# GpSimd makes dBx three slots ahead of the scan, in five buffers

## Chip, core and metric

The kernel runs on one core of a Trainium2 chip. The core has five engines with a queue each, which work side by side and wait for each other by semaphores: TensorE (PE in the profile), VectorE (DVE), ScalarE (ACT), GpSimd (POOL), and SyncE (SP), which here starts nearly all DMAs. The metric is device time in microseconds of one execution, and of a kernel the median of its runs.

## What is computed

A selective scan, a layernorm, a gated feed-forward and a second layernorm, over 4 sequences of 512 tokens and 512 channels, with 16 states to a channel:

```python
dt = softplus(einsum('bld,rd->blr', x, x_proj_w)[..., :16] @ dt_proj_w.T + dt_proj_b)
dA  = exp(dt[..., None] * A)                       # A = -exp(A_log)
dBx = dt[..., None] * B[:, :, None, :] * x[..., None]
h   = dA_t * h + dBx_t                             # step by step along the sequence
y   = einsum('bdn,bn->bd', h, C_t) + D * x
x   = layernorm(x + y)
g, u = x @ (gate_wq * gate_scale).T, x @ (up_wq * up_scale).T
x   = layernorm(x + (silu(g) * u) @ (down_wq * down_scale).T)
```

## The kernel before

The 2048 tokens are cut into NU = 8 units of TU = 256 tokens, two to a sequence. Channels lie on the 128 partitions in KC = 4 groups, so a tile of one unit and one state is 128 x 4 x 256, written 128x1024 in the profile.

Work is laid out in **rounds** r = 0 to 9 of NS = 16 **slots** s. In round r, slot s, DVE scans state s of unit r; that is scan j = 16 r + s. The feed-forward of unit r - 1 and the end of unit r - 2 run in the same round beside it. Each engine has its own loop over rounds and slots, written by hand, and works its instructions off in that order; where another engine's result is needed, it waits for a count in a semaphore. No scheduler reorders anything.

For one scan j the parts are:
- ACT makes the decays E[j % 2] = exp(A dt) in PSUM (exps, L500), one slot ahead.
- POOL makes **dBx** = u B, 128x1024, in buffer j % 4 (dBx_of, L693). u_chan = dt x is made once a round (u_of, L705). B comes as broadcast rows, loaded by SP two states at a time into Bb (L308), behind a count of finished dBx. In an odd unit, the second half of a sequence, POOL also adds the carry to the first column (L699).
- DVE scans: h = E h + dBx (scan, L806). It waits for dBx_mul or, in odd units, dBx_sum, and for ACT's dA_ready.
- PE transposes h into PSUM (L368), and DVE adds it, times C, to acc, in two halves (add, L820).
- In even units POOL copies the last column of h to h_last (keep_last, L673), in the slot after the scan. From these, **carries** (L685) makes the carry of the next unit in two parts: states 0 to 11 in slot 13 of the even round, 12 to 15 in slot 1 of the odd one.

dBx_of(j) waits until the scan that used its buffer is done: with four buffers, dBx j waits for scan j - 4. POOL's loop calls dBx_of(j + 2) in slot j, so it works two slots ahead. dBx 0 and 1 of the whole kernel are made by DVE (L937).

At a round's start comes the **layernorm** of the unit just scanned. In slot 0 DVE makes the last two adds, the statistics (L825, L831) and ve and nm (L833, L834). In slot 1 POOL raises ve to the power of -0.5 and multiplies (rstd_1: the pow L709 and nmr L711). ACT normalizes (L538), PE transposes, ACT and DVE split the result (L544, L848) for the feed-forward, and only behind that in its queue ACT makes the decays of slot 2. In POOL's slot 1 rstd_1 stands ahead of dBx_of(j + 2).

At the kernel's start DVE makes scan 0, then apply_consts (L905 to L912): it scales ds_bc, 128x512, us_sb and gs_sb, 128x14 each, and then comes scan 1.

Of the kernel before, what the change touches and what calls it, by code (L numbers as in the profile page):

```python
# [4 lines left out]
P = 128  # L5
BATCH, SEQ, D = 4, 512, 512
KC = D // P
# [95 lines left out]
def build(nc, x_d, xc_d, A_log, Dw, xproj, dtw, dt_b, wg, gs, wu, us, wd, dscale, identity, out):  # L103
    ctx = ExitStack()
    with ctx:
# [52 lines left out]
        nmr2 = sb("nmr2", [P, UC])  # L158

        Bb = sb("Bb", [P, 4, 2, TU])  # L160
        dBx = sb("dBx", [P, 4, KC, TU])
        h = sb("h", [P, 4, KC, TU])
        xh = sb("xh", [P, KC, TU], fp16)
        xl = sb("xl", [P, KC, TU], fp16)
# [503 lines left out]
        def _(pool):  # L668
# [19 lines left out]
            def dBx_of(j):  # L688
                q, n = j // NS, j % NS
                pool.wait_ge(u_set, q + 1)  # L690
                pool.wait_ge(b_in[j // 2 % 4], 16 * (j // 8) + (16 if j // 2 % 4 else 0))
                wait(pool, scan_done, j - 3)
                nc.gpsimd.tensor_tensor(dBx[:, j % 4], u_chan[:, q % 2],  # L693
                                        Bb[:, j // 2 % 4, j % 2:j % 2 + 1, :].to_broadcast([P, KC, TU]), ALU.mult
                                        ).then_inc(dBx_mul, 1)
                if q % 2 == 1:
                    pool.wait_ge(dBx_mul, j - 1)
                    pool.wait_ge(carry_set, q if n < 12 else q + 1)
                    nc.gpsimd.tensor_tensor(dBx[:, j % 4, :, 0], dBx[:, j % 4, :, 0], carry[:, :, n], ALU.add  # L699
                                            ).then_inc(dBx_sum, 1)  # L700

            def u_of(q):
# [56 lines left out]
            for r, scans, ffn, ends, setup in rounds():  # L759
                for s in range(NS if r <= NU else 13):  # L760
                    j = NS * r + s
                    if ffn and scans and s == 1:
                        rstd_1(r - 1)
                    if r == NU and s == 1:
                        rstd_1_last(0)
                        rstd_1_last(1)
                    if j + 2 < NS * NU:
                        dBx_of(j + 2)
                    if 1 <= j <= NS * NU and ((j - 1) // NS) % 2 == 0:
                        keep_last(j - 1)  # L770
                    if ffn and r % 2 == 1 and s == 1 and scans:
                        carries(r, 12, 16)
                    if ends and r <= NU and s in PLUS_AT:
                        plus_x2(r - 2, PLUS_AT[s])
                    if ends and s in RSTD2_AT:
                        rstd_2(r - 2, RSTD2_AT[s])
                    if setup and s == 4:
                        scale_x(r + 1)
                    if scans and ffn and s in PRODUCT_AT:
                        product(r - 1, PRODUCT_AT[s])  # L780
                    if ffn and scans and s in LOW_AT:
                        for p in LOW_AT[s]:
                            low_h(r - 1, p)
                    if r == NU and 5 <= s < 5 + PAIRS:
                        low_h(r - 1, s - 5)
                    if setup and s == 5:
                        u_of(r + 1)
                    if setup and s == 6 and r % 2 == 0:
                        first_product(r + 1)
                    if setup and s == 13 and r % 2 == 0:  # L790
                        carries(r + 1, 0, 12)

        @block.vector
        def _(dve):
            def scan(j):
# [8 lines left out]
                if j >= 4:  # L804
                    wait(dve, hl_set, lasts(j - 4))
                nc.vector.tensor_tensor_scan(h[:, j % 4].rearrange("p k t -> p (k t)"),  # L806
                                             E[:, j % 2].rearrange("p k t -> p (k t)"),
                                             dBx[:, j % 4].rearrange("p k t -> p (k t)"), 0.0,
                                             ALU.mult, ALU.add).then_inc(scan_done, 1)

            def add(j, c):
# [207 lines left out]
```

## Time and profile before

| | us |
|---|---|
| median of 3 runs | 597.19 |
| lowest, highest | 595.59, 598.36 |
| the profiled execution, whole | 598.66 |
| its span in the profile | 596.9 |
| DVE busy | 538.4 (90%) |
| PE busy | 510.9 (86%) |
| POOL busy | 482.6 (81%) |
| ACT busy | 453.6 (76%) |

The profile is of one execution; the 1.8 us between its span and its time lie outside the first and last instruction. Busy shares are means over unlike stages: the first 16 us are loading and set-up, rounds 0 to 7 last from 16 to about 545 us, at about 66.6 us a round from round 2 to round 5, and the last 52 us are the feed-forward of the last unit, in which DVE and POOL do little.

A row of the timeline gives an instruction's start, its duration, engine, line, operation, and what it writes and reads; instructions of one kind in a row are merged (x2). Square brackets hold the idle time of its engine before it, and the engine and line that the profile takes for the releaser. The releaser is inferred from what came last, and may be another one.

### The profile page before, as it was taken

Reading aid. Unit: us, or ns where it says so; the run is one execution under the profiler, and the core shown is the slowest. Engines: PE = TensorE matmul, PEld = TensorE weight load, DVE = VectorE, ACT = ScalarE, POOL = GpSimd, SP = SyncE. Lnnn points to the kernel's source line nnn. Section 1 sums busy time; section 2 is a strip of 40 time slices with the busy share of each in tenths; the row PEclk is TensorE's granted clock in tenths of the full one; section 3 lists DMA queues with packets and bytes.
Section 4 is the critical chain, followed back from the end, with each engine's and each line's share of the span. In section 5 each row is a group of like instructions: output and inputs, shape, how many; then the busy total and the mean of one; then the engine's idle time right before and its main releaser. Section 6 shows DMA issues by size and latency. Waiting matters only on the chain.

```text
span 596.9 us, 10613 instructions
## 1 busy us (share of the span) xinstructions
PE 510.9 (86%) x3535; PEld 381.1 (64%) x3535; DVE 538.4 (90%) x620; ACT 453.6 (76%) x896; POOL 482.6 (81%) x430
## 2 busy tenths in 40 slices
PE   6656689879997999979997999979998889879995
PEld 4444458754786559754786559745786469755872
DVE  3999988799999999999999999999999999998233
ACT  4898967986789948995889948995699648981341
POOL 2898759697999979997999979997999977992140
PEclk9665668999999899999999999999999999989998
DMA  6978212101221112111221012110112101000000
GB/s 207 377 265 314 90 38 88 28 27 36 72 72 54 35 37 77 67 55 36 72 72 63 27 37 72 41 62 22 37 37 72 31 23 37 37 0 1 1 37 36
DMA packets 22921, 41.71 MB, mean 70 GB/s; under 512 B 3265, under 2 KB 7617, under 8 KB 22866
## 3 DMA queue, kind: packets, MB, share of 16 engines
q1 hardware_dynamic: 21776, 40.85, 20.5%
q8 instruction: 29, 0.48, 0.3%
q10 hardware_dynamic: 1090, 0.17, 0.2%
q14 instruction: 26, 0.21, 0.1%
HBM read 36.68 MB, written 4.33 MB: 69 GB/s over the span
## 4 chain that ended last, share of the span: by engine, by line
PE 35%; ACT 33%; issue 14%; DVE 12%; POOL 3%; DMA 2%; SPq 0%; DVEq 0%; ACTq 0%; POOLq 0%
ACT psE L500 14%; PE psF L380 13%; PE psH L368 9%; PE psF L433 5%; DVE acc L820 5%; ACT L500 4%; ACT sg L554 3%; DVE h L806 3%; PE psF L388 2%; ACT sg L561 2%; ACT L561 2%; ACT hp L576 2%; DVE stage L863 2%; PE psF L404 2%; ACT L528 2%
## 5 line engine op out<-in xcount | busy, mean ns | idle before, releaser
L693 POOL TENSOR_TENSOR dBx<-u_chan,Bb 128x1024 f32<-128x1024 f32 x126 | 297.6, 2363 | 8.0 <-DVE h L806 4.1
L806 DVE TENSOR_TENSOR_SCAN h<-psE,dBx 128x1024 f32<-128x1024 f32 x128 | 292.0, 2282 | 9.1 <-issue 5.2
L500 ACT ACTIVATE psE<-dt_chan,A 128x255 f32<-128x255 f32 x512 | 212.1, 466 | 15.5 <-DVE h L806 15.1
L368 PE MATMUL psH<-ident,h 128*128 128x128 f32 x1024 | 155.7, 293 | 41.2 <-DVE acc L820 34.6
L820 DVE SCALAR_TENSOR_TENSOR acc<-psH,C_tok,acc 128x512 f32<-128x512 f32 x240 | 166.8, 735 | 3.5 <-PE psH L368 3.3
L368 PEld LDWEIGHTS psH<-ident,h 128*128 128x128 f32 x1024 | 122.9, 150 | 73.4 <-DVE h L806 45.5
L380 PE MATMUL psF<-xh,wu 128*128 128x256 f16 x448 | 106.0, 281 | 23.7 <-DVE stage L863 15.6
L380 PE MATMUL psF<-xl,wu 128*128 128x256 f16 x448 | 105.7, 280 | 0.0
L433 PE MATMUL psF<-wd,hp 128*128 128x512 f16 x448 | 103.2, 379 | 0.5
L380 PE MATMUL psF<-xh,wg 128*128 128x256 f16 x448 | 100.5, 273 | 2.8 <-ACT sg L554 2.1
L380 PE MATMUL psF<-xl,wg 128*128 128x256 f16 x448 | 100.4, 273 | 0.0
L739 POOL TENSOR_TENSOR hp<-stage,hp 128x512 f16<-128x512 f32 x56 | 64.3, 1160 | 17.3 <-ACT hp L576 17.3
L433 PEld LDWEIGHTS psF<-wd,hp 128*128 128x128 f16 x448 | 43.2, 98 | 47.1 <-POOL hp L739 2.2
L380 PEld LDWEIGHTS psF<-xh,wu 128*128 128x128 f16 x448 | 45.0, 100 | 37.7 <-DVE stage L863 18.3
L554 ACT ACTIVATE sg<-psF,gs_sb 128x256 f32<-128x256 f32 x112 | 46.2, 465 | 21.4 <-PE psF L380 21.3
L380 PEld LDWEIGHTS psF<-xh,wg 128*128 128x128 f16 x448 | 43.8, 98 | 9.8 <-ACT sg L554 4.0
L380 PEld LDWEIGHTS psF<-xl,wu 128*128 128x128 f16 x448 | 45.0, 101 | 6.2
L380 PEld LDWEIGHTS psF<-xl,wg 128*128 128x128 f16 x448 | 43.8, 98 | 5.0
L863 DVE SCALAR_TENSOR_TENSOR stage<-psF,us_sb,sg 128x256 f32<-128x256 f32 x70 | 30.4, 476 | 18.1 <-PE psF L380 18.1
L538 ACT ACTIVATE acc<-acc,nmr,rstd 128x512 f32<-128x512 f32 x16 | 12.3, 807 | 39.5 <-POOL nmr L711 28.2
L576 ACT CAST hp<-stage 128x512 f16<-128x512 f32 x56 | 33.7, 614 | 8.7 <-DVE stage L863 8.7
L734 POOL TENSOR_TENSOR stage<-stage,sg 128x512 f32<-128x512 f32 x21 | 26.6, 1269 | 5.4 <-ACT sg L561 5.4
(106 smaller groups left out, 461.5 us busy)
## 6 DMA issues: line engine op xcount, KB each, us to landing
Bb<-B_rows SPq DMA_DIRECT2D x63, 256.0 KB, 3.2
x_chan<-in_x_chan SPq DMA_DIRECT2D x8, 512.0 KB, 3.9
x_tok<-in_x SPq DMA_DIRECT2D x8, 512.0 KB, 5.3
out_y<-yb SPq DMA_DIRECT2D x16, 256.0 KB, 2.0
stage<-in_wg SPq DMA_DIRECT2D x2, 896.0 KB, 10.0
stage<-in_wu SPq DMA_DIRECT2D x2, 896.0 KB, 9.1
hp<-in_wg SPq DMA_DIRECT2D x2, 896.0 KB, 9.3
hp<-in_wu SPq DMA_DIRECT2D x2, 896.0 KB, 8.5
```

Of the source, the lines that this page charges most:

```text
L368: last = nc.tensor.transpose(H[c][:, k * P:(k + 1) * P], h[:, j % 4, k, c * P:(c + 1) * P], ident[:])
L380: last = nc.tensor.matmul(ps[:, i * TU:(i + 1) * TU], w16[:, k, t * P:(t + 1) * P], part[:, k, :], start=(k == 0 and part is xh), stop=(k ...
L433: last = nc.tensor.matmul(F[bank("down", q, c)][:], hp[:, part, t, c * P:(c + 1) * P], wd16[:, t, :], start=n in (0, 2 * OT), stop=stop)
L500: nc.scalar.activation(E[:, j % 2, k, 1:TU], dt_chan[:, q % 3, k, 1:TU], ACT.Exp, scale=A[:, k, n:n + 1]).then_inc(dA_ready, 1)
L554: nc.scalar.activation(sg[:, t, :], F[f][:, i * TU:(i + 1) * TU], func, scale=gs_sb[:, t:t + 1]).then_inc(g_set, 1)
L576: nc.scalar.copy(hp[:, 0, 2 * p:2 * p + 2, :], hf[:, p]).then_inc(hh_set, 1)
L693: nc.gpsimd.tensor_tensor(dBx[:, j % 4], u_chan[:, q % 2], Bb[:, j // 2 % 4, j % 2:j % 2 + 1, :].to_broadcast([P, KC, TU]), ALU.mult).then ...
L734: nc.gpsimd.tensor_tensor(hf[:, p], hf[:, p], sg[:, 2 * p:2 * p + 2, :], ALU.mult).then_inc(hq_set, 1)
L739: nc.gpsimd.tensor_tensor(hp[:, 1, 2 * p:2 * p + 2, :], hf[:, p], hp[:, 0, 2 * p:2 * p + 2, :], ALU.subtract).then_inc(hl2_set, 1)
L806: nc.vector.tensor_tensor_scan(h[:, j % 4].rearrange("p k t -> p (k t)"), E[:, j % 2].rearrange("p k t -> p (k t)"), dBx[:, j % 4].rearran ...
L820: nc.vector.scalar_tensor_tensor(acc[:, q % 3, c, :], H[c][:], C_tok[:, q % 3, c, n:n + 1], prior, ALU.mult, ALU.add).then_inc(acc_done, 1)
L863: nc.vector.scalar_tensor_tensor(hf[:, p, i, :], F[f][:, i * TU:(i + 1) * TU], us_sb[:, t:t + 1], sg[:, t, :], ALU.mult, ALU.mult).then_in ...
```

## The change

dBx gets five buffers in place of four. POOL calls dBx_of(j + 3) in slot j, and in slot 0 of the kernel dBx_of(2) besides. dBx j now waits for scan j - 5, so the call in slot j waits for the same scan as before, j - 2. rstd_1 moves behind the slot's dBx_of. The first part of carries moves from slot 13 to slot 12, right behind keep_last, since the first dBx of the odd round is now made in slot 13.

```diff
-        dBx = sb("dBx", [P, 4, KC, TU])
+        dBx = sb("dBx", [P, 5, KC, TU])
...
-                wait(pool, scan_done, j - 3)
-                nc.gpsimd.tensor_tensor(dBx[:, j % 4], u_chan[:, q % 2],
+                wait(pool, scan_done, j - 4)
+                nc.gpsimd.tensor_tensor(dBx[:, j % 5], u_chan[:, q % 2],
...
-                    if ffn and scans and s == 1:
-                        rstd_1(r - 1)
                     if r == NU and s == 1:
                         rstd_1_last(0)
                         rstd_1_last(1)
-                    if j + 2 < NS * NU:
-                        dBx_of(j + 2)
+                    if j == 0:
+                        dBx_of(2)
+                    if j + 3 < NS * NU:
+                        dBx_of(j + 3)
+                    if ffn and scans and s == 1:
+                        rstd_1(r - 1)
                     if 1 <= j <= NS * NU and ((j - 1) // NS) % 2 == 0:
                         keep_last(j - 1)
+                    if setup and s == 12 and r % 2 == 0:
+                        carries(r + 1, 0, 12)
...
-                    if setup and s == 13 and r % 2 == 0:
-                        carries(r + 1, 0, 12)
```

The other uses of dBx (the carry sum and the scan) change their buffer index from j % 4 to j % 5 in the same way. The instructions of PE, ACT and SP stand in the same order as before, and those of DVE too.

POOL at the kernel's start, before: x_tok is scaled by D, then come the first dBx and the copies of last columns.

```order
L745 TENSOR_TENSOR x_tok<-x_tok,D 128x1024
L693 TENSOR_TENSOR dBx<-u_chan,Bb 128x1024 x2
L673 TENSOR_SCALAR h_last<-h 128x4
L693 TENSOR_TENSOR dBx<-u_chan,Bb 128x1024
L673 TENSOR_SCALAR h_last<-h 128x4
```

The same place in the changed kernel:

```order
L745 TENSOR_TENSOR x_tok<-x_tok,D 128x1024
L693 TENSOR_TENSOR dBx<-u_chan,Bb 128x1024 x3
L673 TENSOR_SCALAR h_last<-h 128x4
L693 TENSOR_TENSOR dBx<-u_chan,Bb 128x1024
L673 TENSOR_SCALAR h_last<-h 128x4
```

Three dBx now stand in a row ahead of the first copy, where there were two.

POOL from slot 15 of round 0 to slot 2 of round 1, before (L699 is the carry sum of the dBx ahead of it, L709 and L711 are rstd_1, the last L685 is carries of states 12 to 15):

```order
L673 TENSOR_SCALAR h_last<-h 128x4
L709 TENSOR_TENSOR rstd<-ve,neg_half 128x2
L711 TENSOR_TENSOR nmr<-nm,rstd 128x2
L693 TENSOR_TENSOR dBx<-u_chan,Bb 128x1024
L699 TENSOR_TENSOR dBx<-dBx,carry 128x4
L685 TENSOR_TENSOR carry<-h_last,dA 128x4x4
L693 TENSOR_TENSOR dBx<-u_chan,Bb 128x1024
```

The same place in the changed kernel, from the same copy on:

```order
L673 TENSOR_SCALAR h_last<-h 128x4
L693 TENSOR_TENSOR dBx<-u_chan,Bb 128x1024
L699 TENSOR_TENSOR dBx<-dBx,carry 128x4
L709 TENSOR_TENSOR rstd<-ve,neg_half 128x2
L711 TENSOR_TENSOR nmr<-nm,rstd 128x2
L685 TENSOR_TENSOR carry<-h_last,dA 128x4x4
L693 TENSOR_TENSOR dBx<-u_chan,Bb 128x1024
```

The dBx behind the pow was that of state 3 of the round; the one ahead of it now is that of state 4, and that of state 3 was made a slot earlier.

## Rows read from the trace of the kernel before

**Rows 1.** Page, part 1: busy time, share of the span and instructions.

```profile
PE 510.9 (86%) x3535; PEld 381.1 (64%) x3535; DVE 538.4 (90%) x620; ACT 453.6 (76%) x896; POOL 482.6 (81%) x430
```

**Rows 2.** Groups by line, DVE: busy us, mean ns; idle us before, releasers.

```profile
L806 DVE TENSOR_TENSOR_SCAN h<-psE,dBx 128x1024 f32<-128x1024 f32 x128 | 292.0, 2282 | 9.1 <-issue 5.2 <-POOL dBx L699 1.8 <-ACT psE L500 1.5
```

**Rows 3.** Timeline of round 1, slots 1 to 3: DVE, POOL, ACT.

```profile
92.21 2.29 DVE L806 TENSOR_TENSOR_SCAN h<-psE,dBx 128x1024 f32<-128x1024 f32 x1 [1.82 <-POOL dBx L699]
...
81.59 0.21 POOL L699 TENSOR_TENSOR dBx<-dBx,carry 128x4 f32<-128x4 f32 x1
...
91.69 0.21 POOL L699 TENSOR_TENSOR dBx<-dBx,carry 128x4 f32<-128x4 f32 x1
...
90.45 1.67 ACT L500 ACTIVATE psE<-dt_chan,A 128x255 f32<-128x255 f32 x4
```

**Rows 4.** Timeline, POOL: the pow of rounds 2, 3 and 7.

```profile
149.27 0.70 POOL L709 TENSOR_TENSOR rstd<-ve,neg_half 128x2 f32<-128x2 f32 x1 [4.41 <-DVE nm L834]
...
215.87 0.72 POOL L709 TENSOR_TENSOR rstd<-ve,neg_half 128x2 f32<-128x2 f32 x1 [2.88 <-DVE nm L834]
...
481.56 0.72 POOL L709 TENSOR_TENSOR rstd<-ve,neg_half 128x2 f32<-128x2 f32 x1 [2.90 <-DVE nm L834]
```

**Rows 5.** Timeline, POOL: two dBx, and one with sum up to the next.

```profile
15.73 4.66 POOL L693 TENSOR_TENSOR dBx<-u_chan,Bb 128x1024 f32<-128x1024 f32 x2 [3.83 <-DMA Bb<-B_rows]
...
210.15 2.37 POOL L693 TENSOR_TENSOR dBx<-u_chan,Bb 128x1024 f32<-128x1024 f32 x1
...
212.77 0.22 POOL L673 TENSOR_SCALAR h_last<-h 128x4 f32<-128x4 f32 x1
```

**Rows 6.** Timeline, POOL: the copy of slot 3 in rounds 2 and 6.

```profile
159.62 0.23 POOL L673 TENSOR_SCALAR h_last<-h 128x4 f32<-128x4 f32 x1 [0.80 <-DVE h L806]
...
425.31 0.23 POOL L673 TENSOR_SCALAR h_last<-h 128x4 f32<-128x4 f32 x1 [0.16 <-DVE h L806]
```

**Rows 7.** Timeline of round 3's start: DVE, then ACT.

```profile
215.62 0.16 DVE L834 TENSOR_SCALAR nm<-mv 128x2 f32<-128x2 f32 x1
...
223.83 2.29 DVE L806 TENSOR_TENSOR_SCAN h<-psE,dBx 128x1024 f32<-128x1024 f32 x1 [0.54 <-issue]
...
216.90 1.52 ACT L538 ACTIVATE acc<-acc,nmr,rstd 128x512 f32<-128x512 f32 x2 [4.63 <-POOL nmr L711]
...
222.08 1.66 ACT L500 ACTIVATE psE<-dt_chan,A 128x255 f32<-128x255 f32 x4
```

**Rows 8.** Timeline of the start, DVE and POOL; last, L673's group.

```profile
8.16 0.43 DVE L922 TENSOR_SCALAR D<-D 128x512 f32<-128x512 f32 x1 [0.70 <-DMA D<-in_Dw]
...
18.86 1.82 DVE L910 TENSOR_SCALAR ds_bc<-ds_bc,small 128x512 f32<-128x512 f32 x1
20.60 0.22 DVE L911 TENSOR_SCALAR us_sb<-us_sb,small 128x14 f32<-128x14 f32 x1
20.73 0.16 DVE L912 TENSOR_SCALAR gs_sb<-gs_sb 128x14 f32<-128x14 f32 x1
20.93 2.29 DVE L806 TENSOR_TENSOR_SCAN h<-psE,dBx 128x1024 f32<-128x1024 f32 x1
...
20.35 0.41 POOL L673 TENSOR_SCALAR h_last<-h 128x4 f32<-128x4 f32 x1
20.73 2.37 POOL L693 TENSOR_TENSOR dBx<-u_chan,Bb 128x1024 f32<-128x1024 f32 x1
...
L673 POOL TENSOR_SCALAR h_last<-h 128x4 f32<-128x4 f32 x64 | 14.8, 231 | 9.8 <-DVE h L806 9.8
```

**Rows 9.** Line L879 (min/median/max ns, first and last start); a dBx beside it.

```profile
L879 DVE TENSOR_SCALAR ve<-mv x16: 153/154/154, 175.7 to 592.4; 128x1 f32<-128x1 f32 x16
...
173.48 2.38 POOL L693 TENSOR_TENSOR dBx<-u_chan,Bb 128x1024 f32<-128x1024 f32 x1
```

**Rows 10.** Timeline, DVE: the add after scan 1.

```profile
27.08 1.41 DVE L820 SCALAR_TENSOR_TENSOR acc<-psH,C_tok,acc 128x512 f32<-128x512 f32 x2 [0.36 <-PE psH L368]
```

More of the change, by code:

```diff
@@ L698, in dBx_of @@
                     pool.wait_ge(carry_set, q if n < 12 else q + 1)
-                    nc.gpsimd.tensor_tensor(dBx[:, j % 4, :, 0], dBx[:, j % 4, :, 0], carry[:, :, n], ALU.add
+                    nc.gpsimd.tensor_tensor(dBx[:, j % 5, :, 0], dBx[:, j % 5, :, 0], carry[:, :, n], ALU.add
                                             ).then_inc(dBx_sum, 1)
@@ L807, in scan @@
                                              E[:, j % 2].rearrange("p k t -> p (k t)"),
-                                             dBx[:, j % 4].rearrange("p k t -> p (k t)"), 0.0,
+                                             dBx[:, j % 5].rearrange("p k t -> p (k t)"), 0.0,
                                              ALU.mult, ALU.add).then_inc(scan_done, 1)
```

## Prediction

> **What bounds the kernel now.** Read the busy shares first, then where VectorE (DVE) is idle, then which of those gaps GpSimd (POOL) could have caused. DVE is busy 90% of the span and POOL 81% [rows 1], and over 128 scans DVE sat idle before a scan for only 9.1 us in all [rows 2]. From slot 2 on DVE's scans and adds follow each other; what the change can give back is a part of those 9.1 us, and what it can cost is whatever it puts into DVE's row.
>
> The one gap that the profile lays at POOL's door is 1.8 us in round 1. The rows take it away. The scan at 92.21 is that of slot 3 and needs POOL's fourth carry sum of the round, which began at 81.59; the sum at 91.69 is three slots further on and only ended last. What ended just before 92.21 is ScalarE's decay for slot 3, the fourth set of the round: it began at 90.45, took 1.67 us, and ended at 92.12 [rows 3]. So in no round does a scan wait for dBx, and a longer lead alone buys nothing.
>
> **Part 1: the lead of three slots, and the pow behind one more dBx.** No instruction is added or removed. Between two layernorm pows POOL still makes 16 dBx, but the cut lies elsewhere: when the pow of a round comes, dBx 3 and 4 of that round are made too, where before it was dBx 2. Before, POOL stood idle in front of the pow for 4.41 us (round 2), 2.88 us (round 3) and 2.90 us (round 7) [rows 4]; the question is whether what is put there fits.
>
> Prices: two dBx in a row take 4.66 us, so one is 2.33 us; one with its carry sum takes 212.77 - 210.15 = 2.62 us from start to start, so a sum is 0.29 us [rows 5].
>
> One of the two moved dBx doesn't reach the pow's gap. In an even round the copy of the last state in slot 3 waits for the scan of slot 2: POOL sat idle 0.80 us before it in round 2 and 0.16 us in round 6 [rows 6]. The new order comes to the same wait with one dBx more done, since it loses its head start waiting for the scans of slots 0 and 1, and from there the two orders go in step, one dBx apart. In odd rounds the waits for scans in slots 2 to 4 and that for the second layernorm's statistics do the same. So per round one dBx, not two, falls into the idle time.
>
> - Before odd rounds (3, 5, 7) it is one dBx and two carry sums more: 2.33 + 2 x 0.29 = 2.91 us into 2.88 to 2.90 us. The pow is late by 0.01 to 0.03 us.
> - Before even rounds (2, 4, 6) the dBx carries no sum and one sum less lies in the stretch: 2.33 - 0.29 = 2.04 us into 4.41 us in round 2. Not late.
>
> What is late next, if the pow is: the pow follows DVE's last layernorm instruction (215.62, 0.16 us) at once, ScalarE's norm starts at 216.90, and the decay for slot 2, 222.08 to 223.74, is what the scan at 223.83 waits for, with DVE idle 0.54 us [rows 7]. There is no slack in this chain, so a late pow costs its lateness 1:1 in rounds 3 and 5. With the layernorm's two small instructions perhaps touched by the end of a dBx that now runs beside them, I take 0.1 us for all rounds (bounds 0 and 0.6).
>
> The rest of the moves costs nothing, by these covers. The B rows that SyncE loads wait for dBx counts, which now come no later, so loads start no later. carries goes from slot 13 to 12, right behind the copy that it needs. The low halves that POOL makes in slots 13 and 14 come a sum or two later, 0.3 to 0.6 us; TensorE, which reads them, is not what DVE waits for there.
>
> **Part 2: the start.** Here POOL has no idle time to give, and this is the term that I expect to decide. Before, POOL made two dBx (15.73 for 4.66 us, [rows 5]), then a copy of four columns at 20.35, then the next dBx at 20.73. Beside them DVE scaled ds_bc, 128x512, from 18.86 in 1.82 us; the same shape took 0.43 us at 8.16, when POOL was idle [rows 8]. It ended at 20.68, 0.29 us after the second dBx (15.73 + 4.66 = 20.39), and POOL's copy at 20.35 took 0.41 us beside it where its mean over 64 is 0.23 (14.8 us / 64). The two engines held each other up, one at a time. Behind ds_bc, DVE has two more of the kind, 128x14, at 20.60 (0.22 us) and 20.73 (0.16 us), and only then scan 1 at 20.93.
>
> In the new order the copy at 20.35 is a third dBx. ds_bc should still get its turn at the end of the second, as POOL's next instruction was seen to come after it. Then the third dBx takes its turn and the 128x14 instruction, issued at 20.60, stands behind it. Upper row: it is held as ds_bc was, for a dBx (2.37 us, the one at 20.73) in place of the copy: 2.37 - 0.23 = 2.14 us. Lower row: small instructions aren't held. The 128x1 ones of the second layernorm took 153 to 154 ns, all 16 alike, and the first of them, at 175.7, ran beside a dBx (173.48 for 2.38 us) [rows 9], and the second 128x14, at 20.73, took its 0.16 us while a dBx started. That prices it at 0. I take the upper one: the first 128x14 is the nearest row in shape and place, and it ended at 20.82, 0.06 us after the copy that was in its way (20.35 + 0.41 = 20.76), as an instruction does that had to wait for it.
>
> The Trainium skill (SBUF — State Buffer, section Who interferes with whom; VectorE: DVE Perf Modes, section Mode 2×_2P — use both read ports for one tensor) states that a one-source VectorE instruction in SBUF with an even outermost size may read through the port pair that it shares with GpSimd, and that whichever engine comes second is blocked for the other's whole instruction; 14 columns are even. By that rule this term is the upper one and the sum 1.9 us; by the 128x1 rows the term is 0 and the sum 0.1 us. The ds_bc row, 1.82 us in place of 0.43, agrees with the rule; no row here shows it for 14 columns.
>
> Of 2.14 us, 0.36 us is given back at once: DVE waited that long at 27.08 for TensorE, which was busy with work that doesn't hang on the scan [rows 10]. From there the scans follow each other through round 0, and round 1's layernorm starts from the last of them, so the rest stays: 1.78 us.
>
> **Sum.** 1.78 + 0.1 = 1.9 us. On the profiled execution that is 598.66 + 1.9 = 600.6 us; that execution lies 1.5 us above the median of the runs, 597.19 us, and on the median the forecast is **599.1 us**, 0.3% more. A measurement of this kernel can tell about 0.5%, 3 us, from no change, so this counts as the same.
>
> **Rivals.**
> - *Nothing is held at the start.* The 128x14 instructions slip through, as the 128x1 ones do. Then 0.1 us is left: 597.3 us. For it: [rows 9]. Against it: the 0.06 us above. Chance 0.27.
> - *The pow is late for real (the other side).* POOL's early waits don't swallow the first moved dBx, and both stand in front of the pow. Before odd rounds 2 x 2.33 + 2 x 0.29 = 5.24 us meet 2.88 us: 2.36 us late in rounds 3 and 5, perhaps 7; that is 4.7 to 7.1 us, 601.9 to 604.3 us without the start. It decides as soon as POOL waits less than about 2.3 us for scans in a round's first slots. For it: only 0.80 and 0.16 us of such waits show now. Against it: they will be longer, since POOL comes to them a dBx earlier and can't pass a scan that isn't done. Chance 0.05.
> - *A second hold at the start.* ds_bc loses its turn to the third dBx too, or the second 128x14 to the fourth: another 2.3 us, 601.4 us. For it: POOL's dBx follow each other without a gap. Against it: at 20.35 DVE won. Chance 0.07.
> - *The profile's releaser is right after all:* scan 3 of round 1 did wait for a dBx, or the new lead frees something that I don't see. 1.8 us back: 595.4 us. Against it: [rows 3]. Chance 0.03.
>
> **How the numbers follow.** The forecast has 0.58, its rivals 0.27, 0.05, 0.07 and 0.03. The runs before lie between 595.59 and 598.36, so each case is good to 1.4 us either way. The range of 8 in 10 runs from the lower end of the rival without a hold (597.3 - 1.4) to the second hold: 596.0 to 601.5. Slower by over 0.5% (above 600.2) are the late pow, most of the second hold and a small part of the forecast's own spread: 0.16. Faster by over 0.5% (below 594.2): 0.03. The same: 0.81.
>
> **What would show it.** In the profile of the changed kernel: 128x14 near 20.6 with a duration above 2 us, and scan 1 near 23 instead of 20.93 (right), or 0.2 us and 20.9 (the first rival). POOL's idle time before the pow falls to near 0 before rounds 3, 5 and 7 and to about 2 us before 2, 4 and 6, and DVE's gap before the scan of slot 2 stays near 0.54 us; a gap of 2 us or more there is the late pow. DVE's gap in slot 3 of round 1 stays, with dBx long made. I am wrong if the pow moves by more than 0.2 us, or if a DVE gap closes that I have put down to ScalarE.

## The result, and the profile after

The changed kernel takes 598.20 us (median of 20 runs, 595.37 to 601.53) beside 594.12 us for the kernel before (20 runs on the same chip, 592.64 to 598.36). The ratio is 1.0053, with a 95% interval of 1.0035 to 1.0072: half a per cent slower, 3.1 us of 594.12. The forecast was 599.1 us, 1.9 us more than before, in a range of 596.0 to 601.5. The time lies in the range, and the sign is right; the loss is 3.1 us where 1.9 us were worked out.

The profiled execution of the changed kernel took 601.53 us, with a span of 599.7 us; the one of before had 598.66 and 596.9. Each lies at or above the top of the 20 runs of its kernel. First the page of the changed kernel: part 1 (busy us, share, instructions), then the groups of dBx and of the scans (busy us, mean ns; idle us before, releasers), which answer to [rows 1, 2].

```profile
PE 513.5 (86%) x3535; PEld 383.3 (64%) x3535; DVE 540.2 (90%) x620; ACT 453.6 (76%) x896; POOL 483.3 (81%) x430
...
L693 POOL TENSOR_TENSOR dBx<-u_chan,Bb 128x1024 f32<-128x1024 f32 x126 | 297.7, 2367 | 15.9 <-DVE h L808 11.8
L808 DVE TENSOR_TENSOR_SCAN h<-psE,dBx 128x1024 f32<-128x1024 f32 x128 | 291.8, 2280 | 10.3 <-issue 6.5
```

The instructions are the same in number, and the scans take as long as before (2280 ns beside 2282). DVE is 1.8 us busier, although it has nothing new to do, and its idle time before the scans rose from 9.1 to 10.3 us, where a longer lead of dBx could at most have lowered it.

**The start.** The timeline of the changed kernel, POOL, then DVE (start, duration, instruction, idle time before and its releaser); it answers to [rows 5, 8].

```profile
15.09 7.15 POOL L693 TENSOR_TENSOR dBx<-u_chan,Bb 128x1024 f32<-128x1024 f32 x3 [3.83 <-DMA Bb<-B_rows]
...
15.91 2.29 DVE L808 TENSOR_TENSOR_SCAN h<-psE,dBx 128x1024 f32<-128x1024 f32 x1 [0.56 <-ACT psE L500]
...
18.48 1.55 DVE L912 TENSOR_SCALAR ds_bc<-ds_bc,small 128x512 f32<-128x512 f32 x1
19.95 2.32 DVE L913 TENSOR_SCALAR us_sb<-us_sb,small 128x14 f32<-128x14 f32 x1
22.19 0.16 DVE L914 TENSOR_SCALAR gs_sb<-gs_sb 128x14 f32<-128x14 f32 x1
22.38 2.29 DVE L808 TENSOR_TENSOR_SCAN h<-psE,dBx 128x1024 f32<-128x1024 f32 x1
```

Three dBx stand in a row, and the first 128x14 scaling, us_sb, takes 2.32 us where it took 0.22: it begins at 19.95, as the second dBx ends, and is over when the third is, at 22.24 (15.09 + 7.15). Scan 1 comes 6.47 us after scan 0 (22.38 - 15.91), and came 4.64 us after it before (20.93 - 16.29, scan 0 of before began at 16.29): 1.83 us more.

**What came behind it.** The same execution from 25 to 43 us: PE, ACT, then scans 4 and 6 on DVE.

```profile
28.96 1.74 PE L368 MATMUL psH<-ident,h 128*128 128x128 f32 x8 [1.67 <-DVE acc L822]
30.63 3.78 PE L404 MATMUL psF<-dtin,dtw_sb 17*128 17x256 f32 x8
...
32.74 0.58 ACT L522 COPY dt_chan<-psF 128x512 f32<-128x512 f32 x1 [2.08 <-PE psF L404]
34.45 0.58 ACT L522 COPY dt_chan<-psF 128x512 f32<-128x512 f32 x1 [1.12 <-PE psF L404]
...
37.91 1.06 ACT L528 ACTIVATE dt_chan<-dt_chan 128x1024 f32<-128x1024 f32 x1
...
32.89 2.28 DVE L808 TENSOR_TENSOR_SCAN h<-psE,dBx 128x1024 f32<-128x1024 f32 x1
...
42.04 2.29 DVE L808 TENSOR_TENSOR_SCAN h<-psE,dBx 128x1024 f32<-128x1024 f32 x1 [1.44 <-issue]
```

And the kernel before, the same places:

```profile
27.97 1.29 PE L368 MATMUL psH<-ident,h 128*128 128x128 f32 x8 [0.26 <-DVE acc L820]
29.19 1.99 PE L404 MATMUL psF<-dtin,dtw_sb 17*128 17x256 f32 x8
...
31.02 1.06 ACT L522 COPY dt_chan<-psF 128x512 f32<-128x512 f32 x2
...
34.96 1.06 ACT L528 ACTIVATE dt_chan<-dt_chan 128x1024 f32<-128x1024 f32 x1
...
31.90 2.28 DVE L806 TENSOR_TENSOR_SCAN h<-psE,dBx 128x1024 f32<-128x1024 f32 x1
...
39.09 2.29 DVE L806 TENSOR_TENSOR_SCAN h<-psE,dBx 128x1024 f32<-128x1024 f32 x1
```

Read this as a chain. Because scan 1 is late, PE waits 1.67 us (0.26 before) for the add that frees the bank for scan 2's transposes. The eight products behind them (L404, which make dt of round 1) then take 3.78 us where they took 1.99. ACT waits 2.08 and 1.12 us for them with its copies (L522), its softplus comes at 37.91 for 34.96, and behind the softplus stand the decays of scan 6: scan 6 waits 1.44 us and starts at 42.04, not 39.09. In the table of stretches the clock column shows what happened to PE. Changed kernel first, then before, 26 to 31 and 31 to 36 us (stretch, length, busy time and instructions of PE, PEld, DVE, ACT, POOL, granted clock, DMA share, GB/s):

```profile
26.00:31.00 5.00, 3.17 (x19) 2.28 (x18) 5.00 (x4) 4.27 (x9) 3.85 (x3) 0.84 1.02 410
31.00:36.00 5.00, 5.00 (x16) 3.70 (x15) 4.67 (x5) 2.14 (x5) 4.25 (x3) 0.50 1.04 391
```

```profile
26.00:31.00 5.00, 4.71 (x27) 3.33 (x26) 4.64 (x5) 3.88 (x8) 2.79 (x4) 0.95 1.03 417
31.00:36.00 5.00, 2.47 (x14) 1.90 (x14) 5.00 (x6) 4.97 (x9) 4.82 (x3) 0.73 1.04 392
```

From 31 to 36 us the changed kernel's PE ran at 0.50, its lower level of 1.2 GHz, for the whole stretch. Counted from scan 0 to keep out the loads ahead of it, scan 1 is 1.83 us later than before, scan 6 is 3.33 us later (42.04 - 15.91 beside 39.09 - 16.29), and the first scan of round 1 still 3.33 us (81.01 - 15.91 = 65.10 beside 78.06 - 16.29 = 61.77). From there to the end of the span both take the same: 518.7 and 518.8 us. So in these two profiles the whole loss arises between 15 and 43 us.

**The pow.** POOL's pow in rounds 2, 3 and 6 of the changed kernel, with nm, on DVE, that of round 3 waits for; then DVE's scan of slot 2 in rounds 2 and 3; they answer to [rows 4, 7].

```profile
152.22 0.70 POOL L709 TENSOR_TENSOR rstd<-ve,neg_half 128x2 f32<-128x2 f32 x1 [2.36 <-DVE nm L836]
218.62 0.15 DVE L836 TENSOR_SCALAR nm<-mv 128x2 f32<-128x2 f32 x1
218.91 0.73 POOL L709 TENSOR_TENSOR rstd<-ve,neg_half 128x2 f32<-128x2 f32 x1
418.52 0.70 POOL L709 TENSOR_TENSOR rstd<-ve,neg_half 128x2 f32<-128x2 f32 x1 [2.18 <-DVE nm L836]
...
160.19 2.29 DVE L808 TENSOR_TENSOR_SCAN h<-psE,dBx 128x1024 f32<-128x1024 f32 x1 [0.54 <-issue]
226.77 2.29 DVE L808 TENSOR_TENSOR_SCAN h<-psE,dBx 128x1024 f32<-128x1024 f32 x1 [0.53 <-issue]
```

Before even rounds POOL still waits over 2 us for the statistics (4.41 before in round 2), before round 3 no idle time is left (2.88 before), and the scan that depends on the pow has the gap it had, 0.54 us.

### The profile page after: what moved, and what is told of

It is laid out like the page before. It is cut to its first block and busy times, and to the rows that moved or that the text cites. A ratio compares the mean times of both kernels' runs of the same rounds, so it can differ in the third digit from the quotient of the medians.

```text
span 599.7 us, 10613 instructions
## 1 busy us (share of the span) xinstructions
PE 513.5 (86%) x3535; PEld 383.3 (64%) x3535; DVE 540.2 (90%) x620; ACT 453.6 (76%) x896; POOL 483.3 (81%) x430
## 3 DMA queue, kind: packets, MB, share of 16 engines
HBM read 36.68 MB, written 4.33 MB: 68 GB/s over the span
## 5 line engine op out<-in xcount | busy, mean ns | idle before, releaser
L808 DVE TENSOR_TENSOR_SCAN h<-psE,dBx 128x1024 f32<-128x1024 f32 x128 | 291.8, 2280 | 10.3 <-issue 6.5
```

## The experiments

The tables below count from the start of scan 0 in each profile. "Ratio" is against runs of the kernel before on the same chip.

**The start alone.** The kernel before, with a third dBx ahead of the first copy and nothing else of the change:

```diff
-                    if j + 2 < NS * NU:
+                    if j + 2 < NS * NU and j != 2:
                         dBx_of(j + 2)
+                    if j == 1:
+                        dBx_of(4)
```

> The kernel before with one thing of the change: POOL makes the third dBx of the start (that of slot 4) ahead of its first copy of last columns, so that three dBx stand in a row; four buffers and a lead of two slots from slot 3 on. Theory (the whole loss is made at the start: a 128x14 instruction of DVE held for a dBx, then TensorE at its lower clock in slot 3): the first 128x14 takes about 2.3 us, scan 1 starts 6.5 us after scan 0 in place of 4.6, the scan of slot 6 waits over 1 us, and the time is 3 us above that of the kernel before, ratio 1.005. Rival (the moves inside the rounds cost it): ratio 1.000, since none of them is here.

Measured: 597.66 us, ratio 1.0054 (1.0028 to 1.0080). us_sb took 2.32 us, scan 1 came after 6.71 us, the dt products took 3.78 us, scan 6 waited 1.43 us. One dBx in another place, in the old buffers and with the old lead everywhere else, gives the whole loss.

**The rest alone.** The changed kernel with the old order at the start:

```diff
                     if j == 0:
                         dBx_of(2)
-                    if j + 3 < NS * NU:
+                    elif j == 1:
+                        dBx_of(3)
+                        keep_last(0)
+                        dBx_of(4)
+                    elif j + 3 < NS * NU:
                         dBx_of(j + 3)
...
-                    if 1 <= j <= NS * NU and ((j - 1) // NS) % 2 == 0:
+                    if 2 <= j <= NS * NU and ((j - 1) // NS) % 2 == 0:
```

> The changed kernel with its start put back: two dBx, the copy, and then the third dBx as before; five buffers, three slots ahead from slot 2 on, the pow behind the dBx, carries in slot 12. Theory (start alone): no 128x14 above 0.3 us, scan 1 4.6 us after scan 0, ratio 1.000, at most 0.001 off for the pow. Rival (the moves inside the rounds): ratio 1.005 as for the whole change.

Measured: 594.67 us, ratio 1.0016 (0.9989 to 1.0043). Its start, POOL and DVE:

```profile
15.33 4.67 POOL L693 TENSOR_TENSOR dBx<-u_chan,Bb 128x1024 f32<-128x1024 f32 x2 [3.77 <-DMA Bb<-B_rows]
19.96 0.40 POOL L673 TENSOR_SCALAR h_last<-h 128x4 f32<-128x4 f32 x1
...
20.20 0.22 DVE L917 TENSOR_SCALAR us_sb<-us_sb,small 128x14 f32<-128x14 f32 x1
```

us_sb takes 0.22 us again, the dt products 1.99. The lead of three slots, the fifth buffer and the pow behind one more dBx cost nothing that this measurement can tell, and gain nothing.

**A fourth dBx.** The changed kernel with one dBx more ahead of the first copy, to see whether the second 128x14 is held as the first is:

```diff
-                    if j + 3 < NS * NU:
+                    if j + 3 < NS * NU and j != 2:
                         dBx_of(j + 3)
+                    if j == 1:
+                        dBx_of(5)
```

> The changed kernel with a fourth dBx, that of slot 5, also ahead of the first copy of last columns. Theory (DVE and POOL take turns, one instruction each, so each small DVE instruction that finds a dBx waiting ahead of it waits for all of it): now the second 128x14 is held too, about 2.3 us, scan 1 starts about 8.6 us after scan 0, and the time is at least 5 us above the kernel before, ratio 1.008 or more. Rival (only one instruction is ever held, since the two small ones go through together once DVE has its turn): as in the changed kernel, second 128x14 0.16 us, ratio 1.005.

Measured: 600.07 us, ratio 1.0079 (1.0047 to 1.0111), an interval that overlaps the changed kernel's. Its trace shows one hold, not two:

```profile
20.12 2.32 DVE L915 TENSOR_SCALAR us_sb<-us_sb,small 128x14 f32<-128x14 f32 x1
22.35 0.16 DVE L916 TENSOR_SCALAR gs_sb<-gs_sb 128x14 f32<-128x14 f32 x1
```

gs_sb got through in 0.16 us as the third dBx ended, with the fourth in GpSimd's queue. It looks as if one turn of DVE held both small instructions; the trace has no record of turns. My expectation of a second hold missed. The median says little here: of the ten runs four lie from 595.4 to 596.1 us and five from 600.9 to 602.0, and scan 6 came no later than in the changed kernel (25.35 us after scan 0 beside 26.13).

**Is it the clock?** The changed kernel, with five matmuls of zeros on PE in slot 2 of round 0, ahead of the transposes that wait:

```diff
+                    if r == 0 and s == 2:
+                        pe.wait_ge(c_pos, 1)
+                        for i in range(5):
+                            nc.tensor.matmul(F[1][:, 0:TU], warm[:, 0:P], warm[:], start=True, stop=True)
```

> The changed kernel with five idle TensorE products of 128x256 (on zeros, nobody reads them) put into slot 2 of round 0, where TensorE waited 1.7 us for a scan. Theory (1.8 us of the loss is the hold, and 1.5 us is TensorE's lower clock behind that wait, which makes the eight dt products of slot 3 take 3.8 us in place of 2.0 and the scan of slot 6 wait 1.4 us): the clock stays up, the dt products take about 2 us, the wait before the scan of slot 6 falls below 0.4 us, and the ratio to the kernel before falls from 1.005 to about 1.003. Rival (the later 1.5 us come from the shifted loads or from ScalarE's own queue): the wait stays at 1.4 us and the ratio at 1.005.

Measured: 597.60 us, ratio 1.0044 (1.0014 to 1.0074). us_sb, the dt products and scan 6:

```profile
20.06 2.33 DVE L917 TENSOR_SCALAR us_sb<-us_sb,small 128x14 f32<-128x14 f32 x1
...
30.93 1.99 PE L404 MATMUL psF<-dtin,dtw_sb 17*128 17x256 f32 x8
...
40.54 2.29 DVE L812 TENSOR_TENSOR_SCAN h<-psE,dBx 128x1024 f32<-128x1024 f32 x1 [0.47 <-issue]
```

The hold is there in full, but the dt products are back at 1.99 us. Scan 6 comes 23.86 us after scan 0, beside 26.13 in the changed kernel and 22.80 before. Of these 2.27 us less, 0.66 lie ahead of scan 1, which came 5.81 us after scan 0 and not 6.47, because ds_bc was held for less (0.88 us beside 1.55). That leaves about 1.6 us for the clock, an estimate, near the 1.79 us by which the dt products are shorter; it is about half of the 3.33. The wait before scan 6 is 0.47 us, just over the 0.4 that I expected. In the times the interval includes the changed kernel's 1.0053, so the trace alone shows this share.

**Nothing small between the scans.** The three scalings taken from DVE and given to GpSimd in slots 9 and 10 of round 0; once on the changed kernel, once on the kernel before:

```diff
-                dve.wait_ge(c_inv, 1)
-                dve.wait_ge(dsc_in, 16)
-                nc.vector.tensor_scalar(ds_bc[:], ds_bc[:], small[:, 1:2], None, ALU.mult)
-                nc.vector.tensor_scalar(us_sb[:], us_sb[:], small[:, 2:3], 1.0 / X_UP, ALU.mult, ALU.mult)
-                nc.vector.tensor_scalar(gs_sb[:], gs_sb[:], 1.0 / X_UP, None, ALU.mult).then_inc(scales_set, 1)
-                dve.wait_ge(scales_set, 1)
...
+                nc.gpsimd.tensor_tensor(us_sb[:], us_sb[:], small[:, 2:3].to_broadcast([P, OT]), ALU.mult).then_inc(us_set, 1)
...
+                    if r == 0 and s in (9, 10):
+                        scales(s - 9)
```

> The changed kernel, with the three scalings of constants (128x512, 128x14, 128x14) taken from VectorE's place between scans 0 and 1 and given to GpSimd in slots 9 and 10 of round 0, long before TensorE's tiles need them. Theory (the whole loss comes from the 128x14 scaling that the third dBx holds, and from TensorE's wait and lower clock behind it): with nothing small left between scans 0 and 1 there is nothing to hold; scan 1 starts within 4.5 us of scan 0, the dt products of round 1 take 1.99 us again and not 3.78, and the time is that of before or below it: ratio 0.995 to 1.001. Rival (the third dBx costs through its place on GpSimd, by making the first copy and what waits for it late, whatever VectorE does meanwhile): scan 1 is still some 1.8 us late, and the ratio stays at 1.004 to 1.007.

> The kernel before, with the same three scalings given to GpSimd in slots 9 and 10 of round 0: the partner of the run with the changed kernel, for what the scalings cost without a third dBx. They are 1.82 + 0.22 + 0.16 us between scans 0 and 1 in the trace of before. Theory: scan 1 comes up to 2.0 us sooner after scan 0 (2.6 us instead of 4.64), of which something is lost where the next scans wait for the exponentials; ratio 0.996 to 1.000, and the changed kernel with the same edit lies within 0.2% of it. Rival (dBx made one slot further ahead costs wherever the scalings are): the changed kernel with the edit is 0.4% or more above this one.

Measured: 595.73 us and ratio 1.0027 (0.9997 to 1.0057) with the change, 595.67 us and 1.0032 (1.0002 to 1.0062) without it. Where nothing can be held, the two medians are 0.06 us apart, well inside intervals of 0.3% either way. Both ratios lie above what I expected (at most 1.001 and 1.000). In both, scan 1 comes 2.46 us after scan 0, and the dt products take 1.99 us.

But scan 1 being 2.2 us sooner gained nothing. In the kernel before with this edit, scan 6 comes 23.07 us after scan 0 (22.80 in the plain kernel before). PE shows why, from 22 us on:

```profile
22.21 3.65 PE L389 MATMUL psF<-x_chan,xw 128*48 128x256 f32 x8 [1.56 <-DMA x_chan<-in_x_chan]
25.80 1.97 PE L369 MATMUL psH<-ident,h 128*128 128x128 f32 x8
```

Behind scan 0's transposes PE has the products of the next unit's x, which arrives at 22.2 us, and only at 25.80 come the transposes of scan 1. A scan 1 that is done by then is early enough, whether it began at 18.8 or at 20.9 us. Why these two kernels lie about 0.3% above the plain kernel before, with and without the change alike, no profile of them shows; I leave that open.

**Another form of the same scalings.** The changed kernel, its order untouched, each scaling written with two tensors:

```diff
-                nc.vector.tensor_scalar(ds_bc[:], ds_bc[:], small[:, 1:2], None, ALU.mult)
-                nc.vector.tensor_scalar(us_sb[:], us_sb[:], small[:, 2:3], 1.0 / X_UP, ALU.mult, ALU.mult)
+                nc.vector.tensor_tensor(ds_bc[:], ds_bc[:], small[:, 1:2].to_broadcast([P, D]), ALU.mult)
+                nc.vector.scalar_tensor_tensor(us_sb[:], us_sb[:], small[:, 2:3], inv_x[:, 0:1].to_broadcast([P, OT]), ALU.mult, ALU.mult)
...
```

> The changed kernel, its three dBx at the start and VectorE's order untouched; only the form of the three scalings differs: each multiplies two tensors (the second is one column read again and again: the scale itself, or a column that holds 1/2048) instead of one tensor by a scalar. In every trace so far a one-tensor scaling of 128x14 that starts behind another one, while dBx follow each other on GpSimd, takes 2.32 us, and the scans, which read two tensors, run beside the same dBx at 2.29 us as ever. Theory (what is held is the form with one tensor, and nothing else in the start costs): none of the three takes over 0.7 us, scan 1 comes within 3.7 us of scan 0 (6.47 in the changed kernel), the dt products of round 1 take 1.99 us, ratio 0.999 to 1.003, beside 1.0027 with the scalings on GpSimd. Rival (any VectorE instruction of this place waits for the end of a dBx, as the third dBx is in the way of whatever is small): one of the three still takes 1 to 2.4 us, and the ratio stays at 1.005.

Measured: 598.36 us, ratio 1.0058 (1.0026 to 1.0090). POOL and DVE:

```profile
15.61 7.42 POOL L695 TENSOR_TENSOR dBx<-u_chan,Bb 128x1024 f32<-128x1024 f32 x3 [4.17 <-DMA Bb<-B_rows]
...
18.40 2.42 DVE L914 TENSOR_TENSOR ds_bc<-ds_bc,small 128x512 f32<-128x512 f32 x1
20.74 2.31 DVE L916 SCALAR_TENSOR_TENSOR us_sb<-us_sb,small,inv_x 128x14 f32<-128x14 f32 x1
```

My theory fell: the form with two tensors is held just as long, 2.42 and 2.31 us, and the dt products took 3.78 us again. What all the held instructions share is that everything they read and write lies in SBUF. The scans and adds, which read one operand from PSUM, take 2.29 and about 0.7 us beside the same dBx. That this is the reason is argued, not shown: no run gave a held instruction an operand in PSUM, and the 128x1 instructions of [rows 9], in SBUF too, weren't held. (The Trainium skill, SBUF — State Buffer, section Who interferes with whom, says that a VectorE instruction with two inputs in SBUF competes with a GpSimd instruction that reads SBUF, besides the one-input forms that I had cited; this run agrees. I had read only half of the rule into the expectation.)

**The load of x sooner.** The kernel before with that two-tensor form, and x of the next unit loaded ahead of a piece of weights:

```diff
-            load_weights(1)
             load_chan(1)
+            load_weights(1)
```

> The kernel before with the scalings in the same two-tensor form, and the load of x_chan of round 1 issued ahead of the second piece of weights (896 KB) instead of behind it. In all traces TensorE's products of x_chan wait for that load until 21.8 to 22.8 us, and the exponentials of scan 6 wait for what is made of them; so a scan 1 that is 2.1 us sooner (the scalings on GpSimd, kernel before) left scan 6 where it was: 39.41 beside 39.09. Theory (this load is the floor of the start): the products start by 20.8 us, scan 6 at 37.0 to 38.0, and the median is 0.2 to 0.4% below before's: ratio 0.996 to 0.999. Rival (the floor is ACT's queue of conversions and exponentials, or the weights are then late for their conversions): scan 6 stays at 39 or later, ratio 1.000 to 1.004.

Measured: 596.84 us, ratio 1.0033 (1.0001 to 1.0066). PE:

```profile
20.65 3.34 PE L390 MATMUL psF<-x_chan,xw 128*48 128x256 f32 x8
23.92 1.17 PE L370 MATMUL psH<-ident,h 128*128 128x128 f32 x8
...
27.30 1.94 PE L370 MATMUL psH<-ident,h 128*128 128x128 f32 x8 [1.63 <-DVE acc L822]
29.18 3.78 PE L406 MATMUL psF<-dtin,dtw_sb 17*128 17x256 f32 x8
```

The load was the floor of these products: they begin at 20.65 and don't wait. But now PE is ahead of DVE, waits 1.63 us for the add, and pays with 3.78 us for the dt products; scan 6 comes 24.17 us after scan 0, 1.37 later than before. The rival's numbers came (scan 6 past 39 us, a ratio of 1.000 to 1.004), but neither theory had this reason. It is the changed kernel's mechanism without its cause: here PE came too early, there DVE came too late, and the wait in front of the dt products is the same.

**Two more profiles, for the spread.** Runs of one and the same kernel fall into two groups: of the 113 runs of the kernel before in these comparisons, 88 lie from 592.35 to 596.56 us and 25 from 597.19 to 599.04. To see what differs I took the kernel before once more, and a version of it with twelve matmuls of zeros on PE late in round 0, which was also timed:

```diff
+IDLE_AT += ((0, 11), (0, 13), (0, 14), (0, 15))
...
-                        for i in range(4):
+                        for i in range(3 if r < 2 else 4):
```

> The kernel before, with four matmuls of zeros (three in each of the first uses, 128x256, in the bank of PSUM that is free) added on TensorE in slots 11, 13, 14 and 15 of round 0. In the traces round 1 comes in two forms: with a granted clock of 0.62 from 76 to 90 us and dt products of 3.78 us (before, and the changed kernel), or with 0.94 and 1.99 us (the changed kernel without the third dBx at the start); what follows scan 16 is 4 to 6 us shorter in the second form. Theory (the two clusters of times of one and the same kernel, near 593 and near 598 us, are these two forms): with TensorE kept busy ahead of round 1 the second form comes always; the median falls to 592 to 593.5 (ratio 0.995 to 0.998) and the spread of its runs to under 3 us. Rival (the forms are chance, or have another cause): median and spread stay as before's.

> The kernel before, unchanged, for a second profile of it. Its runs fall near 593 us (most) or near 598 (about one in five); the profile at hand is of a 598.66. Theory (the forms of round 1 are the difference): if this run is near 593, its trace has a granted clock of 0.85 or more from 76 to 90 us, dt products of 1.99 us at 84 to 86 us, and scans 17 and 18 at 7.6 and 11.1 us after scan 16 (8.7 and 14.1 in the profile at hand); up to scan 16 the two are alike within 0.5 us. Rival: the 5 us lie somewhere else, and round 1 is alike.

> The kernel before with matmuls of zeros in slots 11, 13, 14 and 15 of round 0, once more, for a second profile of it. Its first profile (593.43 us) has the short form of round 1, but 8 of its 12 runs took 597 to 600 us. Theory (round 1 is the only place with two forms): a run near 598 has the slow dt products at 86 us in spite of the matmuls. Rival (the matmuls made round 1 short always, and what they add to TensorE's load lowers its clock somewhere else): a run near 598 has a short round 1, and a lower clock and longer gaps in a later stretch, which the table of stretches shows. A run near 593 tells nothing.

(The scans that these texts number 17 and 18 are those of slots 2 and 3 of round 1: the first two of the round are one row of the timeline.)

Measured: the version with the matmuls took 597.81 us, ratio 1.0031 (0.9999 to 1.0064), with 8 of 12 runs above 597: neither the lower median nor the narrower spread that I expected. Its two profiles are of 593.43 and 600.06 us. The second profile of the kernel before is of 594.21 us. The stretch of 76 to 90 us of before (first profile), of before again, and of the version with matmuls in its two profiles:

```profile
76.00:90.00 14.00, 11.66 (x43) 8.20 (x42) 12.25 (x16) 8.14 (x16) 9.38 (x10) 0.62 0.16 48
```

```profile
76.00:90.00 14.00, 11.39 (x69) 8.64 (x67) 12.28 (x16) 10.62 (x22) 9.89 (x10) 0.86 0.20 62
```

```profile
76.00:90.00 14.00, 10.48 (x72) 7.85 (x72) 13.33 (x18) 12.19 (x26) 10.11 (x10) 1.00 0.15 40
```

```profile
76.00:90.00 14.00, 10.62 (x43) 7.77 (x42) 12.03 (x15) 8.98 (x18) 10.20 (x10) 0.67 0.23 65
```

Round 1 has several forms, and the clock goes with them. From its first scan to that of slot 4 it takes 18.75 us at 0.62 and 0.67, 15.81 at 0.86, and 14.57 at 1.00. In all fourteen profiles this stretch has one of these lengths within 0.1 us, with the change or without: 18.75 us in five (before, changed, start alone, matmuls in slot 2, and the 600.06), 15.8 us in two (before again, x sooner), 14.58 us in seven. Counted over 14 us from the round's first scan, the clock is 0.59 to 0.61 in the five, 0.88 in the two and 0.98 to 1.00 in the seven, and the dt products of round 1 take 3.78 us in the five and 1.99 us in the others. Before again has the form in between, which I hadn't expected: slots 2 and 3 come 8.81 and 12.31 us after the round's first scan.

From its first scan to that of round 2, round 1 takes 71.1 us in the five, 66.4 or 66.5 in the two, and in the seven 65.3 us, or 65.7 where the scalings are on GpSimd. Between the two profiles of the kernel before that is 4.65 us, and their spans differ by 4.6 (596.9 and 592.3). It is not the only place: between the two profiles of the version with matmuls, with spans of 591.6 and 598.3 us, round 1 differs by 5.8 us, rounds 3, 4 and 6 are 1.1, 0.6 and 0.7 us longer in the longer one, and its round 0 is 1.1 us shorter.

The matmuls late in round 0 raised the clock there (0.83 and 0.87 from 50 to 76 us beside 0.63), but one of the two runs fell to 0.67 right after, so they don't decide it. What does is open. The profiles of before and of the changed kernel that were compared above are both of the 18.75 us form, so this doesn't touch their comparison. It may touch the medians, since the form of the runs without a profile isn't known.

The version with all edits, scalings on GpSimd and matmuls late in round 0 on the changed kernel:

> The changed kernel with both edits: the three scalings on GpSimd in slots 9 and 10 of round 0, and three matmuls of zeros on TensorE in slots 11, 13, 14 and 15 of round 0. Theory: no hold at the start, round 1 always in its short form; 590.5 to 593 us, ratio 0.990 to 0.998. If the dBx one slot further ahead gains anything in rounds 1 to 7, this one lies below the kernel before with the matmuls; by the trace of the changed kernel it gains nothing there, and the two lie within 0.3% but for the scalings' share. Rival (the scalings on GpSimd make its part of round 0 late: 512 elements at GpSimd's speed among copies and dBx): above the kernel before with the matmuls by over 0.3%.

Measured: 598.26 us, ratio 1.0035 (1.0004 to 1.0066), where I expected 0.990 to 0.998. In its profile, of 595.00 us, nothing is held and round 1 has the 14.58 us form, but 7 of its 12 runs lie above 598. No version here is faster than the kernel before.

One of these profiles shows that the hold isn't the change's own. In the version with matmuls at 593.43 us (its start is the old one), the B rows came late and the two dBx with them:

```profile
16.39 4.85 POOL L694 TENSOR_TENSOR dBx<-u_chan,Bb 128x1024 f32<-128x1024 f32 x2 [4.86 <-DMA Bb<-B_rows]
...
18.50 0.54 DVE L911 TENSOR_SCALAR ds_bc<-ds_bc,small 128x512 f32<-128x512 f32 x1
18.95 2.32 DVE L912 TENSOR_SCALAR us_sb<-us_sb,small 128x14 f32<-128x14 f32 x1
```

ds_bc slipped through and us_sb was held for 2.32 us, without a third dBx. Scan 1 came 5.47 us after scan 0, PE didn't wait, and the dt products took 1.99 us. So a scan 1 that is 0.83 us later than before's 4.64 didn't bring the lower clock; scan 6 came 0.62 us later (23.42 beside 22.80).

The start of the profiles side by side (us; the second to last column is PE's wait in front of the transposes ahead of the dt products):

| kernel | scan 0 to scan 1 | scan 0 to scan 6 | PE's wait | dt products |
|---|---|---|---|---|
| before | 4.64 | 22.80 | 0.26 | 1.99 |
| before again | 4.90 | 22.40 | 0.74 | 1.99 |
| rest alone | 4.31 | 22.49 | 0.22 | 1.99 |
| before, scalings on GpSimd | 2.46 | 23.07 | none | 1.99 |
| changed, scalings on GpSimd | 2.46 | 22.33 | none | 1.99 |
| before, matmuls late in round 0, 600.06 us | 4.78 | 22.92 | 0.26 | 1.99 |
| before, matmuls late in round 0, 593.43 us | 5.47 | 23.42 | none | 1.99 |
| changed, all edits | 2.45 | 23.57 | none | 1.99 |
| changed, matmuls in slot 2 | 5.81 | 23.86 | none | 1.99 |
| x sooner | 4.33 | 24.17 | 1.63 | 3.78 |
| a fourth dBx | 6.16 | 25.35 | 1.57 | 3.78 |
| changed | 6.47 | 26.13 | 1.67 | 3.78 |
| start alone | 6.71 | 26.36 | 1.67 | 3.78 |
| changed, two-tensor scalings | 7.35 | 27.20 | 1.60 | 3.78 |

In the five profiles in which PE waited 1.57 to 1.67 us there, the dt products took 3.78 us; in the other nine, with waits of 0.74 us or less, 1.99.

## Why the prediction was right, and where it was too small

**What bounds the kernel: right.** The gap of 1.82 us in slot 3 of round 1 is still there, with dBx long made. The changed kernel, POOL, ACT, DVE, answering to [rows 3]:

```profile
75.03 0.21 POOL L699 TENSOR_TENSOR dBx<-dBx,carry 128x4 f32<-128x4 f32 x1
...
93.43 1.67 ACT L500 ACTIVATE psE<-dt_chan,A 128x255 f32<-128x255 f32 x4
...
95.18 2.29 DVE L808 TENSOR_TENSOR_SCAN h<-psE,dBx 128x1024 f32<-128x1024 f32 x1 [1.82 <-POOL dBx L699]
```

The fourth carry sum of the round, which this scan needs, ran at 75.03, 20 us ahead of it. The decay ended at 95.10, and the scan follows at 95.18. The profile names POOL again, for a sum of another dBx that ended last. What the prediction could not see is that this gap isn't in every run. The second profile of the kernel before has none there:

```profile
89.80 2.28 DVE L806 TENSOR_TENSOR_SCAN h<-psE,dBx 128x1024 f32<-128x1024 f32 x1
```

It stands in the five profiles with the 18.75 us form of round 1 and in no other.

**Part 1, the pow: right in size.** Before even rounds 2.04 us were to go into POOL's idle time, and it fell by 2.05 us in round 2 (4.41 to 2.36); before odd rounds 2.91 us into 2.88 us, and no idle time is left. In round 3 the pow starts 0.29 us after nm does, beside 0.25 before [rows 4, 7]: 0.04 us late, where 0.01 to 0.03 us were worked out. The rest alone, at 1.0016 (0.9989 to 1.0043), has room for the 0.1 us and not for the 4.7 us of the rival.

**Part 2, the hold: right in kind and nearly in size.** The first 128x14 takes 2.32 us and the second 0.16. The term was 2.14 us; scan 1 came 1.83 us later, since us_sb is 2.10 us longer (2.32 - 0.22) and ds_bc, held until the second dBx ends, happened to be 0.27 us shorter (1.55 instead of 1.82).

**Part 2, what is given back: the step that failed.** "Of 2.14 us, 0.36 us is given back at once ... From there the scans follow each other through round 0 ... so the rest stays". The first half holds: scan 4 is only 1.37 us later (32.89 - 15.91 beside 31.90 - 16.29), so 0.46 us was given back. The second half doesn't: in round 0 the scans hang on one more thing, the dt of the next round, which PE makes behind scan 2's transposes and ACT turns into softplus ahead of the decays of scan 6. I read the 0.36 us as slack on PE and didn't follow PE's queue past it. There a late scan makes PE wait 1.67 us, the dt products begin 1.82 us later relative to scan 0 (30.63 - 15.91 beside 29.19 - 16.29), and at the lower clock they take 1.79 us more. So 3.33 us stay in the profile instead of 1.78, near the 3.1 us that the times show, and the ratio came out 0.5% up instead of 0.3%. That the loss comes from the start and needs the scalings there is shown by the start alone (1.0054) and by the pair with the scalings on GpSimd (0.06 us apart); how it divides between hold and clock is read from traces only.

**The base.** The forecast of 599.1 us was built on 597.19 us, a median of 3 runs; over 20 runs the kernel before has 594.12. The two medians of 20 runs lie 4.1 us apart (the paired ratio gives 3.1), 2.2 us more than forecast; with a base 3.1 us too high, that leaves the measured 598.2 us 0.9 us under the forecast. Two errors worked against each other, and that the time fell so near the forecast is luck. On the base of 594.12 us the rival with a second hold would have come to 598.3 us, nearer to the 598.20 than the forecast's 596.0; only the 0.16 us of gs_sb tells the two apart.

## What to carry to other kernels

When a long GpSimd instruction moves into a row of others, look for what VectorE does there entirely in SBUF: a 0.2 us instruction can be held for the whole of it, so look for a place where GpSimd is idle or has a wait (no run here tried one). Price a late instruction not only by the next gap that swallows it, but by the queue of every engine that waits for it: here about half the loss, by the trace, came from TensorE's clock, which fell after a wait of 1.67 us in front of eight products that ScalarE was waiting for. And a load that comes sooner can cost in the same way, if it only moves the wait behind the work.

## What was not expected of the hardware

- A 128x14 scaling on VectorE, 0.16 to 0.22 us by itself, took 2.31 to 2.33 us in six profiles, with one tensor as with two, each time until a GpSimd dBx (2.36 us) ended. A second one right behind the first was never held (0.16 us), not even with a fourth dBx in GpSimd's queue.
- The eight dt products took 1.99 us at the higher clock and 3.78 us at the lower one; a single wait of 1.57 to 1.67 us just ahead of the transposes in front of them went with the lower one in five profiles of five, and five matmuls of zeros ahead of them brought the higher one back. A wait of that length doesn't do it everywhere: in round 1 of the rest alone PE waited 1.67 us for a scan, and the transposes behind the wait took 1.10 us, the dt products 1.99.
- Round 1 takes 14.6, 15.8 or 18.75 us from its first scan to that of slot 4, with a granted clock of about 1.0, 0.88 or 0.6 over its first 14 us; two profiles of one and the same kernel show two of these forms. No edit tried here decides it.
